# Two PSUM banks for the query products and one for both feature halves of the output projection

## The edit

Query jobs from the seventh on go to bank 5 if their number is even and to bank 7 if it is odd; a query product waits until VectorE has taken out the product two jobs before, where it waited for the one just before. Both halves of the output projection go to bank 6: the second half waits for the addition of the first, and the first half for the addition of the second half of the unit before.

```diff
         def query_bank(job):
 
-            return bank(FIRST_BANKS[job] if job < LEAD else Q_BANK)
+            return bank(FIRST_BANKS[job] if job < LEAD else Q_BANK + job % 2 * 2)
...
                 dve.wait_ge(y_done, KT * unit + m + 1)
-                dve.tensor_tensor(x[:, m, toks(c)], x[:, m, toks(c)], bank(Y_BANK + m), ALU.add
+                dve.tensor_tensor(x[:, m, toks(c)], x[:, m, toks(c)], bank(Y_BANK), ALU.add
                                   ).then_inc(y_added, 1)
...
-                now(pe, qt_set, FIRST_FREE[job] if job < LEAD else job)
+                now(pe, qt_set, FIRST_FREE[job] if job < LEAD else job - 1)
                 out = query_bank(job)
...
-                now(pe, y_added, KT * (unit - 1) + m + 1)
+                now(pe, y_added, KT * unit + m)
                 cols = slice(128 * m, 128 * (m + 1))
                 for a in range(NP):
-                    last = mm3(bank(Y_BANK + m), wo[:, h, 0, a, cols], wo[:, h, 1, a, cols], oTh[:, h, a, :],
+                    last = mm3(bank(Y_BANK), wo[:, h, 0, a, cols], wo[:, h, 1, a, cols], oTh[:, h, a, :],
                                oTl[:, h, a, :], a == 0, a == NP - 1)
```

## The program it belongs to

```python
q = rms_norm(hidden_states @ q_a_w, q_a_ln_w) @ q_b_w        # 32 heads x (128 + 64 rotated)
kv = rms_norm(c_kv, kv_a_ln_w) @ kv_b_w                      # 32 heads x (128 keys + 128 values)
scores = (einsum('bqhd,bkhd->bhqk', q_pass, k_pass) + einsum('bqhd,bkd->bhqk', q_rot, k_rot)) * scale
p = softmax(where(causal, scores, min))
out = einsum('bhqk,bkhd->bqhd', p, v).reshape(B, S, NH * DV)
x = x + out @ o_w                                            # 256 features
x = x + wkv(layernorm(x), ctx)
x = x + experts(layernorm(x))
```

## The kernel as it stood

| what | value |
|---|---|
| time, median of three runs | 1101.93 us (1101.0 to 1102.92) |
| the profiled execution's own time | 1098.72 us |
| its span | 1096.9 us |
| TensorE busy with matmuls | 961.7 us (88%) |
| VectorE, ScalarE, GpSimd busy | 680.1, 495.0, 574.1 us |
| granted TensorE clock, mean | 0.938 |
| transposes of the probabilities (line 1506): TensorE's idle time before them | 53.3 us, of it 53.0 released by GpSimd's p, line 636 |
| query products, first matmuls (line 1388, ps<-qn1h,mw): idle before them | 4.5 us, of it 3.0 released by VectorE's qt, line 835 |
| first matmuls of a projection half (line 1388, ps<-oTh,wo): idle before them | 0.9 us, released by VectorE's oTl, line 853 |

### Profiler output for the unedited kernel

How to read it: one execution, slowest core, us unless ns; L and a number is a source line. 1 busy time by engine, 2 the same in 40 slices (tenths; PEclk the granted TensorE clock), 3 DMA queues, 4 the chain that set the end, 5 groups by cost and what they waited for, 6 DMA issues and landing times.

```text
span 1096.9 us, 17486 instructions
## 1 busy us (share of the span) xinstructions
PE 961.7 (88%) x5345; PEld 724.9 (66%) x5345; DVE 680.1 (62%) x1381; ACT 495.0 (45%) x1689; POOL 574.1 (52%) x541
## 2 busy tenths in 40 slices
PE   6999799999979889979889989888768789799975
PEld 3657577777657657657667667666546567588865
DVE  1255666666697797687697688787255762244431
ACT  1212256555545555545455555556345333244440
POOL 1111555555566676666675767666376664133330
PEclk9987799999999999999999999999888899899998
DMA  9994175565434334424423633421121121023326
GB/s 284 253 249 150 39 215 189 158 228 169 128 84 131 106 90 137 112 77 119 137 80 97 187 96 99 133 77 49 45 55 50 56 64 53 0 83 95 91 82 231
DMA packets 79354, 130.97 MB, mean 119 GB/s; under 512 B 10624, under 2 KB 47936, under 8 KB 79264
## 3 DMA queue, kind: packets, MB, share of 16 engines
q1 hardware_dynamic: 62800, 82.76, 27.6%
q0 software_dynamic: 16464, 47.10, 14.0%
HBM read 71.98 MB, written 41.06 MB: 103 GB/s over the span
## 4 chain that ended last, share of the span: by engine, by line
PE 46%; POOL 18%; issue 16%; DVE 13%; DMA 4%; ACT 2%; SPq 1%; POOLq 0%; DVEq 0%; ACTq 0%
PE ps L1388 41%; POOL qa L631 6%; POOL p L636 4%; DMA qs<-qt 3%; PE ps L1506 2%; POOL hs L681 2%; DVE qt L835 2%; PE ps L1770 1%; DVE nmax L841 1%; DVE ps L1075 1%; PE ps L1794 1%; POOL wo L703 1%; DVE qa L832 1%; POOL v L664 1%; POOL g L661 1%
## 5 line engine op out<-in xcount | busy, mean ns | idle before, releaser
L636 POOL TENSOR_TENSOR p<-p,pinv 128x512 f32<-128x512 f32 x128 | 133.0, 1039 | 198.3 <-DVE pinv L848 198.1
L1237 ACT ACTIVATE p<-ps,nmax 128x128 f32<-128x128 f32 x512 | 180.8, 367 | 111.1 <-DVE nmax L841 108.3
L631 POOL TENSOR_TENSOR qa<-qa,qs 128x512 f32<-128x512 f32 x128 | 163.5, 1277 | 42.3 <-DMA qs<-qt 42.0
L1388 PEld LDWEIGHTS ps<-ka,qa 128*128 128x128 f32 x1024 | 139.3, 197 | 3.6
L1388 PE MATMUL ps<-ka,qa 128*128 128x128 f32 x1024 | 137.6, 279 | 0.0
L1251 ACT ACTIVATE oTh<-ps 128x256 fp32r<-128x256 f32 x128 | 49.0, 383 | 184.5 <-PE ps L1388 184.5
L1506 PE MATMUL ps<-ident,p 128*128 128x128 f32 x512 | 82.9, 285 | 53.3 <-POOL p L636 53.0
L832 DVE TENSOR_TENSOR qa<-ps,rope 128x512 f32<-128x512 f32 x128 | 87.0, 679 | 62.7 <-PE ps L1388 61.6
L1388 PE MATMUL ps<-qn1h,mw 128*128 128x512 f32 x256 | 116.3, 454 | 4.5 <-DVE qt L835 3.0
L1506 PEld LDWEIGHTS ps<-ident,p 128*128 128x128 f32 x512 | 58.1, 142 | 93.7 <-POOL p L636 76.7
L1237 ACT ACTIVATION_READ_ACCUMULATOR p<-ps,nmax 128x1 f32 x512 | 105.1, 205 | 0.0
(11 more groups left out here) (230 smaller groups left out, 1994.2 us busy)
## 6 DMA issues: line engine op xcount, KB each, us to landing
mw<-mws POOLq DMA_DIRECT2D x24, 1024.0 KB, 5.5
hs<-hrow SPq DMA_DIRECT2D x64, 258.0 KB, 9.0
qs<-qt SPq DMA_DIRECT2D x256, 64.0 KB, 2.0
wo<-wos POOLq DMA_DIRECT2D x24, 512.0 KB, 4.1
mws<-mw SPq DMA_DIRECT2D x8, 1024.0 KB, 8.2
raw_m<-in_head SPq DMA_DIRECT2D x8, 896.0 KB, 6.3
raw_v<-in_head SPq DMA_DIRECT2D x8, 640.0 KB, 6.4
rows<-hs SPq DMA_DIRECT2D x39, 129.0 KB, 2.1
```

Source lines behind the costliest of these rows:

```text
L631: pool.tensor_tensor(query, query, qs[:, job % 2, :], ALU.subtract).then_inc(q_set, 1)
L636: pool.tensor_tensor(p[:, n % 2, :, :], p[:, n % 2, :, :], pinv[:, n % 2, :].unsqueeze(2).to_broadcast([128, HG, S]), ALU.mult).then_inc(s ...
L1237: last = act.activation(p[:, n % 2, hd, :], bank(S_BANK + n % 2)[:, hd * S:hd * S + S], ACT.Exp, bias=nmax[:, n % 2, hd:hd + 1], accum_out ...
L1388: return pe.matmul(out, lhsT, rhs, start=start, stop=stop, **kw)
```

## Expected

TensorE was taken to set the pace in the attention loop, its 53.3 us idle term, released by GpSimd's division, left alone. Sum: 1101.9 + 0 + 1.0, about 1102.9 us, expected between 1099 and 1106.

## Measured

Change in run time: +0.42%.

| what | before | after |
|---|---|---|
| time, median of 12 runs | 1102.25 us | 1105.23 us (1100.68 to 1111.9) |
| ratio | 1 | 1.0042, 95% interval 1.0023 to 1.0061 |
| the profiled execution's own time | 1098.72 us | 1105.02 us |
| its span | 1096.9 us | 1103.2 us |
| granted TensorE clock, mean | 0.938 | 0.933 |

A forecast was written before the change was run, and what follows sets the result against it.

The forecast's parts named there:

- the second query bank is worth nothing: Query products in the attention loop: the removed wait for VectorE's emptying was always met, so removing it is worth 0.
- its 3.0 us belonged to two jobs ahead of it: Before the loop, jobs four and five: waits of 1.96 and 1.03 us at 110 and 113 us, untouched by the change.
- sharing one bank costs nothing inside the loop: Second projection halves in the loop: the first half's addition ends some 3 us early, so the added wait costs 0.
- the end costs about 1.0 us: Last unit's back-to-back halves: addition of 0.69 us plus hand-overs between TensorE and VectorE, about 1.0 us on the path.
- 0.71 stood on a difference within 0.2%: Whole kernel: chance 0.71 of a time within 0.2% of before; 0.09 for faster, 0.20 for slower.
- The strongest way to the other side: First chunk or beside the waves: spare time gone, some seven units losing 0.7 us each, about 1108 us; slower: 0.20.

The follow-up runs named there:

- the kernel with the tail undone: The changed kernel with the last unit's two projection halves put back into two banks, without the wait between them: ratio 0.9995 and 0.9996 to the kernel before.

## Looking back

### Why the prediction was partly wrong

The main cause of the slowdown is the end of the attention loop, not the loop. There the last two halves of the output projection stand back to back, and with one bank TensorE sits idle for 0.78 us, while VectorE adds the first half, right where it runs at half clock. The wait costs 1.0 to 1.1 us by itself, and in four of six traces with it the half clock then lasted into the experts' part. The changed kernel measured 1.0042 against the kernel before (1.0029 ± 0.0009 over three series); with the last unit alone put back to two banks it measured 0.9995 and 0.9996 (0.9997 ± 0.0008 together). "The tail" below is the stretch at that place, from the start of the first of the last two additions to the experts' first gate product; it grew by 3.2 us in the mean.

**That the second query bank is worth nothing: right.** The prediction said that the wait for the product just before was always met in the loop, and that its 3.0 us belonged to two jobs ahead of it. Both waits were still there after the change, with 3.1 us together, and the kernel with all of the change but the last unit was no faster than before.

**That sharing one bank costs nothing inside the loop: right, from a row read wrongly.** About 3 us were said to lie between the first half's addition, ending at 505.14 us, and the second half behind the value products of 507.84. But that addition is the one of its unit's second half, and behind 507.84 no projection follows. The right pair in the kernel before is this:

```profile
498.63 0.68 DVE L861 TENSOR_TENSOR x<-x,ps 128x512 f32<-128x512 f32 x1
...
502.75 0.50 PE L1388 MATMUL ps<-oTh,wo 128*128 128x512 f32 x1
```

That leaves 3.4 us, much the same by luck. In the changed kernel's trace the time to spare is 1.3 us at the least, in the unit before the last (778.14 to 779.47 us), and TensorE waits for an addition ahead of a second half once, at the very end. The changed loop took, to the start of the tail, 786.1 to 794.2 us in seven traces (mean 789.7); the old loop took 787.5 to 790.9 in four (mean 789.4). The jumps of 1 to 2 us between the first two traces, which would have made a fine story about the loop, were scatter: waits marked "issue" and short stretches of half clock that come and go with the same program, often at the same few steps, and with either loop.

**That the end costs about 1.0 us: the step that failed.** The place and the wait were right, but the wait was taken for the whole cost. The term counted the length of the addition and two hand-overs, as if all else behind it would only move, and put the clock at nothing. The wait itself was priced well: where the second half ran at full clock, the last two additions stood 2.43 us apart with the wait and 1.40 without it; where all of it ran at half clock, they stood 3.70 apart, of which six matmuls of 0.43 us make 2.6. The whole end measured 3.2 us, so about 2.1 of it, by this estimate, is the clock. By place it falls into two parts of similar size. The distance of the two additions grew from 1.4 to 2.4 us in the three traces without the wait (mean 1.9) to 3.5 in the mean of six with it. In two of the traces without the wait the clock rose before or during the second half, whose matmuls ended 0.23 us apart; in the kernel before it rose with the last of them; behind the idle time they all ran at half clock, 0.43 apart, in five of six. The time from the second addition to the experts' first gate product was 6.5 us in all traces without the idle wait; with it, it was 8.6 to 9.1 in four of six, because the granted clock stayed at 0.5 for 5.2 to 6.2 us beyond the start of that addition, and 6.5 in the other two. That makes 1.6 + 1.5 = 3.2 us, up to rounding. The prediction had a sign of it at hand: just ahead of the tail TensorE waited 3.64 us for the last probabilities, and the tail's first matmuls were 0.43 us apart, half clock. A wait laid into such a place can be paid with more than its length.

How much more went with the moment at which the clock had fallen. In the four traces with the wait whose last transposes of the probabilities, just ahead of the tail, ran wholly at half clock, the tail took 12.3 to 12.8 us; in the two whose transposes began at full clock, 10.2 and 8.9. Without the wait it stayed at 7.9 to 8.9 in either case. That the moment of the fall decides is a pattern of nine traces, not an experiment.

That it is the idleness, and not the later start of the second half, that kept the clock low, is argued and not shown. With two matmuls of no use put into the gap the tail took 8.9 us in both traces, but both are of the kind in which the clock had fallen late, where the wait alone gave 10.2 and 8.9. In timed runs the filled kernel lay at 1.0016 ± 0.0009, against 1.0029 ± 0.0009 unfilled and 0.9997 ± 0.0008 without the wait: between the two, about half of the loss given back in the mean, at the edge of the scatter. The Trainium skill ("TensorE: Matmul & The Clock Gate", section "What's actually happening") says that the default state is the throttled one and that activity releases it. These traces agree so far: without the wait the granted clock went from 0.5 (1.2 GHz) to 1.0 (2.4 GHz) 6.6 to 8.8 us after the start of the last transposes, with it after 7.1 and 10.6 in two and after 15.8 to 16.8 in four (read from stretches of half a microsecond).

**The chances.** The median of 1105.2 us lies within the range of 1099 to 1106, but because the range was wide, not because the sum was right; 0.71 stood on a difference within 0.2%. A tail of 3.2 us in place of 1.0 is 0.29%, and the first twelve executions measured 0.42%, with an interval that holds both the 0.29% and some scatter upwards. The strongest way to the other side that was named, second halves delayed within the first chunk, did not come about.

What stays open: the kernel before with its last two halves alone put into one bank measured 1.0018, 1.0003 and 1.0074 in three series. Together, 1.0023 ± 0.0012, this agrees with 3.2 us, but it leans on the third series, and the single series do not go with their tails in the traces (10.2, 12.6 and 8.9 us). So it is the kernel with the tail undone that carries the cause. What else moves whole series was not tried.

### What to carry to other kernels

When a buffer is given away because "the loop has time to spare", look at the last iteration by itself: there the steps that gave the time to spare are missing, and the wait stands on the path. Price an idle moment of TensorE by the clock around it: where rows just ahead of it show half clock, ask how long the clock stays there, not only how long the wait is. Before a trace is taken as proof of a cure, look whether the clock stood the same ahead of it in the trace it is held against. And a second buffer for a wait that the trace never shows in the loop buys nothing, however natural it looks.

### What the runs showed of the hardware

A wait of 0.78 us, the same in six traces, lengthened the same stretch from 7.9 to 8.9 us without it to anything between 8.9 and 12.8, according to when the granted clock rose. The four longest, 12.3 to 12.8, all followed transposes that ran wholly at half clock (1.11 to 1.12 us), the two others transposes that began at full clock (0.76 and 0.82). With two matmuls of 512 columns that nobody reads put into the wait it took 8.9 both times, behind transposes of 0.74 and 0.82 us.

TensorE's waits marked "issue" come ahead of query products near 151 us in all eleven traces and near 231 in nine, with 0.2 to 1.2 us at the first place and 0.2 to 2.2 at the second, in the same program too: the changed kernel had 1.23 and 2.22 in one trace, 0.26 and 0.88 in another. What they are, no run here shows.
